# Prefix sums in nine tiles of 127 keys with a carry row, three graphs in flight, score rows through memory

**Profile.** The page is one execution under the profiler, slowest core; times in us unless marked ns, Lnnn a source line. Parts: engine busy times, 40 slices in busy tenths (PEclk is TensorE's granted clock), DMA queues, the critical chain, the costliest instruction groups (busy, mean ns, idle before and its releaser), DMA issues.

```text
span 2359.0 us, 32149 instructions
## 1 busy us (share of the span) xinstructions
PE 2160.9 (92%) x9456; PEld 1619.9 (69%) x9456; DVE 1400.0 (59%) x2799; ACT 1343.1 (57%) x2172; POOL 606.8 (26%) x799
## 2 busy tenths in 40 slices
PE   4779999898999999999999999999999998999865
PEld 3548677685867768686776858677685867768554
DVE  5327465574756657475665847557584755747455
ACT  1345575646556564656656565665656666465643
POOL 1131403224041331404133140413314041331400
PEclk6889999999999999999999999999999999999987
DMA  4261534525254362525436152543615354261521
GB/s 156 92 204 51 185 122 146 180 95 184 92 177 147 127 198 85 179 98 183 147 124 201 69 181 106 183 152 114 205 69 180 110 174 165 103 214 59 182 72 45
DMA packets 210684, 327.61 MB, mean 139 GB/s; under 512 B 35603, under 2 KB 118291, under 8 KB 210581
## 3 DMA queue, kind: packets, MB, share of 16 engines
q1 hardware_dynamic: 177812, 225.69, 29.3%
q0 software_dynamic: 32768, 100.88, 12.7%
HBM read 175.31 MB, written 151.20 MB: 138 GB/s over the span
## 4 chain that ended last, share of the span: by engine, by line
PE 75%; DMA 12%; issue 4%; DVE 4%; ACT 3%; SPq 1%; POOL 1%; POOLq 0%; ACTq 0%; DVEq 0%
PE ps L713 12%; PE ps L640 10%; PE ps L645 8%; PE ps L662 7%; PE ps L619 5%; PE ps L621 5%; PE ps L620 5%; PE ps L673 4%; DMA got<-sums,split_i 3%; DMA resid<-act_rows 3%; PE ps L703 3%; PE ps L653 2%; DMA sums<-s_out 2%; DMA out_dram<-y 2%; PE ps L582 2%
## 5 line engine op out<-in xcount | busy, mean ns | idle before, releaser
L713 PE MATMUL ps<-h,p 128*128 128x259 f32 x2048 | 463.5, 384 | 6.9 <-ACT p L844 5.0
L713 PEld LDWEIGHTS ps<-h,p 128*128 128x128 f32 x2048 | 389.5, 191 | 84.6 <-issue 23.9
L490 POOL DMA_INDIRECT sorted_rows<-hrow,rank_i x128 | 154.5, 1207 | 939.0 <-DVE rank_i L989 815.7
L1059 DVE SCALAR_TENSOR_TENSOR p<-alpha,key_rest,beta 128x512 f32<-128x512 f32 x256 | 189.0, 749 | 249.5 <-PE ps L713 212.4
L640 PE MATMUL ps<-h_sorted,steps 128*128 128x512 f32 x512 | 253.8, 605 | 13.1 <-POOL steps L508 13.0
L796 ACT ACTIVATE s_out<-ps 128x512 f32<-128x512 f32 x256 | 152.0, 594 | 162.3 <-PE ps L645 153.8
L662 PE MATMUL ps<-post,w_sb 128*128 128x256 f32 x1024 | 234.0, 382 | 1.3 <-DVE post L1019 1.3
L662 PEld LDWEIGHTS ps<-post,w_sb 128*128 128x128 f32 x1024 | 194.9, 191 | 31.4 <-DVE post L1019 4.6
L645 PE MATMUL ps<-s_out,ident 128*128 128x512 f32 x448 | 215.6, 592 | 0.0
L508 POOL TENSOR_SCALAR steps<-tri,e_key 128x128 f32<-128x128 f32 x256 | 110.0, 437 | 400.2 <-PE ps L640 211.5
L619 PE MATMUL ps<-wf_hi,act_hi 128*128 128x512 f32 x512 | 205.9, 402 | 0.0
(11 more groups left out here) (144 smaller groups left out, 3784.0 us busy)
## 6 DMA issues: line engine op xcount, KB each, us to landing
sums<-s_out SPq DMA_DIRECT2D x256, 256.0 KB, 3.1
h_sorted<-sorted_rows SPq DMA_DIRECT2D x64, 513.0 KB, 5.7
act_rows<-act_f SPq DMA_DIRECT2D x128, 256.0 KB, 2.0
resid<-act_rows SPq DMA_DIRECT2D x64, 512.0 KB, 5.7
x_in<-x_dram SPq DMA_DIRECT2D x32, 512.0 KB, 5.2
y<-x_dram SPq DMA_DIRECT2D x32, 512.0 KB, 4.4
out_dram<-y SPq DMA_DIRECT2D x32, 512.0 KB, 5.6
adj_in<-adj_dram SPq DMA_DIRECT2D x8, 512.0 KB, 3.3
```

What stands on the lines that cost most here:

```text
L713: last = pe.matmul(ps[:, q, 0:H2 + 1], p[:, n % RING, block_of(q)], h2[:, j, 0:H2 + 1], start=(j == 0), stop=(j == NT - 1))
L1059: dve.scalar_tensor_tensor(p[:, n % RING, :], alpha[:, nodes(h)], key_rest[:, j:j + 1], beta[:, nodes(h)], ALU.add, ALU.max).then_inc(p_to ...
```

**Starting point.**

| | before |
|---|---|
| time, median of 3 runs | 2352.57 us (2350.99 to 2358.63) |
| profiled execution, time / span | 2360.72 us / 2359.0 us |
| granted TensorE clock, mean of the span | 0.948 |
| TensorE matmul busy | 2160.9 us (92%) |
| TensorE weight loads busy (overlapped) | 1619.9 us (69%) |
| VectorE busy | 1400.0 us (59%) |
| ScalarE busy | 1343.1 us (57%) |
| GpSimd busy | 606.8 us (26%) |
| chain that ended last | TensorE 75%, DMA 12%, issue 4%, VectorE 4%, ScalarE 3% |

**Computes.**

```python
def _gat(inp, adj_mask, W, a):
    h = inp @ W
    f1, f2 = h @ a[:F_, 0], h @ a[F_:, 0]
    e = leaky_relu(f1[:, :, None] + f2[:, None, :], 0.2)
    if adj_mask is not None:
        e = where(adj_mask[None] > 0, e, -9e15)
    return elu(einsum('bij,bjf->bif', softmax(e, axis=2), h))

out = relu(x @ mlp1_w + mlp1_b)
out = elu(_gat(relu(out), None, W_fc, a_fc)) + out
out = relu(out @ mlp2_w + mlp2_b)
out = relu(elu(_gat(relu(out), adj, W_hand, a_hand)) + out)
return layernorm(x + out)
```

**Change tried.** Prefix sums run over nine tiles of 127 keys. Row 0 of a sorted tile is a carry row: ScalarE copies row 0 of the tile two before it out of its bank into it (`cr`), and the triangular matrix has a matching row of ones, so one matmul per tile remains (18 of them, two banks). The three rows that were spread by matmuls are turned by one transpose each (alpha and beta together), evicted, stored to memory and read back to all partitions. `hrow` has four buffers instead of eight, `s_out` six instead of four; `elu1`, `resid` and part of `y` are folded into `got`, `post` and `act2`. The transposes of `tr` use one bank, read after every one by `v`; `mlp2` shares a bank with `res`. The lists of steps are new, with steps up to three graphs back. The diff, cut:

```diff
...
+KP = 127
+NK = 9
+NP = 2 * NK
+PAD_KEY = -3.0e38
 RING = 6
+LEAP = 2
...
     "PE": """
...
+        tr:3:2 h:7:1 res:0:2 h2:0:2 h2:1:2 mlp2:2:2 mlp2:3:2 tr:4:2 xt:0:0 res:1:2 tr:5:2 h2:2:2 mlp2:4:2 mlp2:5:2
+        tr:6:2 h2:3:2 res:2:2 tr:7:2 h2:4:2 mlp2:6:2 mlp2:7:2 h2:5:2 preT:0:1 res:3:2 h2:6:2 h2:7:2 preT:1:1
+        preT:2:1 den:0:1 preT:3:1 lspr:0:2 preT:4:1 srow:0:2 preT:5:1 preT:6:1 mlp1:0:0 preT:7:1 preT:8:1 mlp1:1:0
+        preT:9:1 preT:10:1 mlp1:2:0 preT:11:1 preT:12:1 preT:13:1 preT:14:1 preT:15:1 preT:16:1 preT:17:1 mlp1:3:0
+        abt:0:2 xt:1:0 h:0:0 h:1:0 mlp1:4:0 mlp1:5:0 mlp1:6:0 mlp1:7:0 h:2:0 krow:0:0 krow:1:0 tr:0:1 frow:0:0 h:3:0
+        turn:0:0 att2:0:2 att2:1:2 att2:2:2 att2:3:2 att2:4:2 att2:5:2 att2:6:2 att2:7:2 h:4:0 att2:8:2 att2:9:2
+        att2:10:2 att2:11:2 att2:12:2 tr:1:1 h:5:0 att2:13:2 att2:14:2 att2:15:2 mlp2:0:1 tr:2:1 mlp2:1:1 h:6:0
...
     "ACT": """
...
+        ekeys:0:1 relu2:6:2 relu2:7:2 h2c:2:2 sev:0:1 act2n:3:2 cr:0:1 h2c:3:2 sev:1:1 cr:1:1 sev:2:1 denc:0:1
+        cr:2:1 cr:3:1 sev:3:1 sev:4:1 cr:4:1 src:0:2 cr:5:1 sev:5:1 sev:6:1 cr:6:1 relu:0:0 sev:7:1 cr:7:1 cr:8:1
+        sev:8:1 bexp:0:1 cr:9:1 sev:9:1 relu:1:0 sev:10:1 cr:10:1 sev:11:1 cr:11:1 sev:12:1 cr:12:1 cr:13:1 sev:13:1
+        cr:14:1 sev:14:1 cr:15:1 sev:15:1 sev:16:1 sev:17:1 acthi:0:0 acthi:1:0 abc:0:2 relu:2:0 relu:3:0 acthi:2:0
...
-            return (n // 2, 1) if n % 2 else (NT - 1 - n // 2, 0)
+            return (n // 2, 1) if n % 2 else (NK - 1 - n // 2, 0)
...
                     elif kind == "hs":
                         if n == 0:
-                            hold(scattered, T(128, 128, ahead))
-                        sp.dma_start(h_sorted[:, 2 * n:2 * n + 2, :], sorted_v[:, 2 * n:2 * n + 2, :])\
+                            for i in range(4):
+                                hold(scattered[i], T(32, 32, ahead))
+                        sp.dma_start(h_sorted[:, n, :], sorted_dram[n * KP:n * KP + P, :])\
                           .then_inc(sorted_loaded, 16)
...
-                        hold(sums_read, T(16, n + 1, ahead))
-                        sp.dma_start(sums_dram[k * P + m:(k + 1) * P + m, m * H:(m + 1) * H], s_out[:, n % 4, :])\
-                          .then_inc(s_stored[n % 4], 16)
+                            hold(w_ready1, T(8, 0, ahead))
+                        hold(sums_read, T(NP, n + 1, ahead))
+                        first = k * KP + m
+                        sp.dma_start(sums_dram[first:first + KP, m * H:(m + 1) * H], s_out[1:P, n % 6, :])\
+                          .then_inc(s_stored[n % 6], 16)
...
+                    elif kind == "abd":
+                        hold(ab_ready, T(1, 1, ahead))
+                        hold(ab_loaded, T(16, 0, ahead))
+                        sp.dma_start(row_dram[0:2, :].rearrange("s (t n) -> (s t) n", n=P), rows_out[0:2 * NT, :])\
+                          .then_inc(ab_stored, 16)
+                    elif kind == "abl":
+                        hold(ab_stored, T(16, 16, ahead))
+                        hold(p_top, T(16, 0, ahead))
+                        sp.dma_start(alpha_beta[:], row_dram[0:2, :].rearrange("(o s) n -> o (s n)", o=1)
+                                     .to_broadcast([P, 2 * N])).then_inc(ab_loaded, 16)
+                    elif kind == "srd":
+                        hold(seen_row_ready, T(1, 1, ahead))
+                        hold(seen_loaded, T(16, 0, ahead))
+                        sp.dma_start(row_dram[2:3, :].rearrange("s (t n) -> (s t) n", n=P), rows_out[0:NT, :])\
+                          .then_inc(seen_stored, 16)
+                    elif kind == "srl":
+                        hold(seen_stored, T(16, 16, ahead))
+                        hold(seen_set, T(8, 0, ahead))
+                        sp.dma_start(seen_row[:], row_dram[2:3, :].to_broadcast([P, N]))\
+                          .then_inc(seen_loaded, 16)
...
+            pool.memset(tri[0:1, 0:P], 1.0).then_inc(tables_set, 1)
+            pool.memset(tri[:, P:P + 1], 1.0).then_inc(tables_set, 1)
+            pool.memset(tri[0:1, 2 * P:4 * P], 0.0).then_inc(tables_set, 1)
...
+                    if kind == "keyc":
+                        wait(pool, f2_ready, T(1, 1, ahead))
+                        wait(pool, scattered[n % 4], T(32, 16 * (n // 4), ahead))
+                        pool.sem_inc(waited_pool)
+                        pool.tensor_scalar(hrow[:, n % 4, H:H + 1], f2_col[:, n:n + 1], 1.0, 1.0, ALU.mult, ALU.mult)\
+                            .then_inc(key_put, 1)
...
-                        if n >= 3:
-                            wait(pe, hrow_ready, T(8, n - 2, ahead))
+                        if n >= 2:
+                            wait(pe, hrow_ready, T(8, n - 1, ahead))
                         elif n == 0:
-                            wait(pe, post_ready, T(4, 0, ahead))
-                            wait(pe, act2_ready, T(8, 0, ahead))
-                        acc = ps[:, 4 + n % 3, :]
+                            wait(pe, sums_read, T(NP, 0, ahead))
+                        acc = ps[:, 4 + n % 2, :]
...
-                    elif kind in ("preT", "preC"):
+                    elif kind == "preT":
                         k, m = tile_sum(n)
-                        acc = ps[:, 4 + n % 3, :]
-                        if kind == "preT":
-                            wait(pe, step_ready, T(16, n + 1, ahead))
-                            if n >= 3:
-                                wait(pe, sums_read, T(16, n - 2, ahead))
-                            pe.matmul(acc, steps[:, n % 4, :], h_sorted[:, k, 0:H], start=True, stop=(n < 2))\
-                              .then_inc(tri_done, 1)
-                        else:
-                            wait(pe, sums_read, T(16, n - 1, ahead))
-                            edge = P - 1 if m else 0
-                            pe.matmul(acc, ident[:, edge:edge + 1].to_broadcast([P, P]), s_out[:, (n - 2) % 4, :],
-                                      start=False, stop=True).then_inc(rest_done, 1)
+                        wait(pe, step_ready, T(NP, n + 1, ahead))
+                        if n >= 2:
+                            wait(pe, sums_read, T(NP, n - 1, ahead))
+                            wait(pe, carry_put, T(NP - 2, n - 1, ahead))
+                        pe.matmul(ps[:, 4 + n % 2, :], steps[:, n % 3, :], h_sorted[:, k, 0:H], start=True, stop=True)\
+                          .then_inc(tri_done, 1)
                     elif kind == "tr":
                         wait(pe, r_ready, T(8, n + 1, ahead))
-                        if n >= 2:
-                            wait(pe, post_ready, T(4, n // 2, ahead))
+                        wait(pe, post_ready, T(8, n, ahead))
                         for f in range(KH):
-                            to = (f % 2) * 2 * P + (n % 2) * P
-                            last = pe.transpose(ps[:, 4 + f // 2, to:to + P], elu1[:, n % 4, block_of(f)], ident[:])
+                            last = pe.transpose(ps[:, 6, block_of(f)], got[:, n % 4, H + f * P:H + (f + 1) * P], ident[:])
                         last.then_inc(tr_done, 1)
...
                     elif kind == "mlp2":
                         q, o = n // 2, n % 2
                         if o == 0:
-                            wait(pe, post_ready, T(4, q + 1, ahead))
+                            wait(pe, post_ready, T(8, 2 * q + 2, ahead))
                             if q:
-                                wait(pe, act2_ready, T(8, 2 * q, ahead))
+                                wait(pe, res_ready, T(4, q, ahead))
+                            else:
+                                wait(pe, den_read, T(1, 1, ahead))
                         for k in range(KH):
-                            last = pe.matmul(ps[:, 6, o * 2 * P:(o + 1) * 2 * P], w2_sb[:, k, block_of(o)],
+                            last = pe.matmul(ps[:, 7, o * 2 * P:(o + 1) * 2 * P], w2_sb[:, k, block_of(o)],
                                              post[:, q % 2, k, :], start=(k == 0), stop=(k == KH - 1))
...
                     elif kind == "srow":
                         wait(pe, pos_ready, T(1, 1, ahead))
-                        for t in range(NT):
-                            last = pe.matmul(ps[:, 2 + t // TH, block_of(t % TH)],
-                                             key_pos[:, t:t + 1].to_broadcast([P, P]), ident[:], start=True, stop=True)
-                        last.then_inc(seen_row_done, 1)
-                    elif kind in ("aspr", "bspr"):
+                        pe.transpose(ps[0:NT, 2, 0:P], key_pos[:], ident[:]).then_inc(seen_row_done, 1)
+                    elif kind == "abt":
                         wait(pe, cols_ready, T(1, 1, ahead))
-                        col, bank, done = ((alpha_col, 2, alpha_done) if kind == "aspr" else (beta_col, 0, beta_done))
-                        if kind == "bspr" and here(b, ahead + 1):
-                            wait(pe, f_row_ready, T(1, 1, ahead + 1))
```

(160 more changed lines are left out.)

213 lines of the change are left out of this document (103 added, 110 removed).

**Estimate beforehand.** TensorE was taken to bound the kernel, busy 129.8 of 135 us. Removing about 15.4 us per graph, 246 us in all, gave 2106 us; giving back 54 us for stalls made 2160 us, range 2080 to 2270.

**Outcome.** The kernel now needs 116.8% more time.

| | before | after |
|---|---|---|
| time, median of 4 runs | 2353.65 us (2350.99 to 2358.63) | 5105.06 us (5091.85 to 5109.35) |
| profiled execution, time / span | 2360.72 / 2359.0 us | 5091.85 / 5090.1 us |
| granted TensorE clock, mean | 0.948 | 0.682 |

The ratio is 2.1675, with a 95% interval from 2.1619 to 2.1731. The engines are busy about as long as before (TensorE 2203.0 us after 2160.9); in the rest of the span they stand still. These are parts 1 and 4 of the page of after: busy time with its share of the span, and the chain that ended last.

The account below looks back on a forecast made before the run.

Parts of the forecast that it names:

- a TensorE kept as full as it was: Whole kernel: about 15.4 us less work per graph, 246 us in all, giving 2106 us if TensorE's fullness stays unchanged.
- waits on ScalarE and on shared banks: Prefix tiles 11 to 17, some 2.5 us per graph; single transpose bank and second layer's bank, another 1 us; 54 us given back.
- The strongest way to end slower: Prefix tiles without overlap (+11 us), shared banks' chains (about 12 us): period grows some 7.6 us, about 2475 us; slower 0.08.
- the whole 15.4 us: TensorE, per graph: net work removed by dropped carry matmuls and spreads, less added tiles and transposes; 246 us in all.
- the 14 carry matmuls: TensorE, prefix tiles: fourteen matmuls per graph go, at 0.86 us each, saving 12.0 us.
- the three spreads: TensorE: three spreads of columns over 128 partitions become two small transposes, -5.3 us and about +0.3 us per graph.
- the two tiles: TensorE, prefix stage: two more tiles per graph, costing +1.7 us.
- The carry copy: ScalarE, beside the eviction in each of sixteen tiles: one row, priced like a copy of 4 partitions at 579 ns.
- three graphs in flight: Setup, fill and drain: little extra cost at the ends, since absent graphs' steps are skipped.
- the score rows' trip through memory: Score rows stored to memory and read back: should hide behind other graphs; no cost was given.

**Why the prediction was wrong: 127 rows do not spread over the DMA engines.**

**The main cause.** The prediction said 2160 us; the kernel took 5105 us. It counted what TensorE and ScalarE gain and pay, and took the stores of the prefix sums as they were. But a tile has 127 rows to store instead of 128, and such a store runs at 25 to 28 GB/s, about what one of sixteen DMA engines carries (6.6% of their time), and takes 10.0 us of SyncE's queue where the one of 128 rows took 0.32 us. Eighteen of them are 180 us for a graph whose whole period had been 138 us, and the next graph's `act_lo`, which shares memory with the rows being stored, waits until they have landed (2052.0 us in all). With only that store split into 112 and 15 rows the changed kernel took 2586.7 us; with both of its 127-row stores split, 2370.8 us. The other way round, the old kernel with its 128-row store sent as 127 and 1 rows took 4611 us, and as 112 and 16 rows 2371 us.

The Trainium skill, "DMA: Bandwidth & Descriptors", section "Why a DMA increments its semaphore by 16 and not by 1", states it: a transfer is split over the largest number of engines, up to 16, that divides the size of the slowest dimension on both sides, with "127 partitions" as its example of one engine. These runs agree: about 26 GB/s and 6.6% of sixteen engines' time at 127 rows, and no such hold at 112, 16 or 15.

**The step that failed** is a term that the sum left at nothing, without a reason: the stores of the prefix sums. The prediction reckoned 2106 us for a TensorE kept as full as it was and gave back 54 us for waits on ScalarE and on shared banks. TensorE could stay full only while those stores kept up, and the diff changed their shape. The trace of before had the number for the check, 256 stores of 128 rows, 3.1 us to landing, and the prediction did not price them again; they cost 180 us of queue a graph. The mean granted clock of 0.68, and the prefix matmuls of 894 ns instead of 605 ns, came along with the standing still.

**The strongest way to end slower** was put into the carry copies, which ScalarE makes between tiles, and the shared banks, at 2475 us. It was the wrong place: splitting two stores, with those copies and banks in place, takes 2734 us off. Its sum was also wrong: it sets 18 new tiles against the 30 matmuls of before (+11 us) and then takes off the whole 15.4 us, in which 10.3 us for those same matmuls are counted already. Added up once, the period grows by some 18 us, and the time would be about 2640 us.

**What was right.** TensorE's instructions fell from 9456 to 8336, 70 for a graph: just the 14 carry matmuls and the three spreads less the two tiles and two transposes. The carry copy was priced like the eviction, 594 ns; it took 571 ns. With both stores split TensorE waited 36.3 us for carry copies, 2.3 us a graph where the prediction had 2.5 us. That three graphs in flight cost little extra at the ends came out in sum: with both stores split the first five periods took 607.4 us instead of 695.2 us, and the drain behind the last graph's small turn 271.7 us instead of 181.6 us.

**What was too small, even with the stores mended.** The prediction gave back 3.4 us a graph for stalls. With both stores split, ten periods of the steady state average 140.8 us. From the 138.3 us of before, the 15.4 us of removed work would leave 122.9 us. TensorE's standing time grew from 5.5 to 14.9 us, by 9.4 us, and its busy time, 125.9 us, is 8.5 us more than 132.8 - 15.4 = 117.4 us, at a mean granted clock of 0.93 instead of 0.97. Together that is 17.9 us lost against 15.4 us won. Waits that the prediction did not name are among them: 53.6 us over the run for GpSimd's scaled matrices (13.0 us before), and 51.5 us for ScalarE's `act_f`, which itself stood 21.5 us for `act_lo` and so behind the stores. Nor did the score rows' trip through memory hide, as the prediction had it: VectorE stood 173.7 us for the `seen` row, though what that costs the kernel was not tried.

The period no longer seems to be set by the amount of TensorE's work. One graph's way through sort, sorted load, prefix tiles, store, gather and back into the buffers seems to set it. Putting VectorE's `xtlo` step, for which TensorE waits, ahead of its work on gathered rows gained nothing (2379 us). Putting GpSimd's last six scalings ahead of its gathers of row sums on top of that, which lets the gathers come 2.8 us later, cost 30 us (2409 us). That reading is argued from the traces, not shown, and which link would have to be cut stays open. One candidate is `got`, which now also holds what `elu1` held, so that the next gather waits for the transpose on TensorE (500.8 us in total on GpSimd with both stores split) instead of VectorE's `max` (168.3 us before); giving it a buffer back was not tried. Another is the memory that `s_out` and `act_lo` share; separating the two was not tried either.

**What to carry to other kernels.**

When a change alters the number of rows of a transfer, price the transfer again: keep the row count a multiple of 16, or split off a remainder, 112 and 15 instead of 127. Look at small transfers of the same shape too, since what stands behind one on the queue waits for it. And removing work from a full engine may pay only until the chain of one item through the other engines becomes the longer one, as seems to have happened here; add that chain up before counting the gain.

**What the hardware showed that was not expected.**

A store of 127 rows of 2 KB ran at 25 to 28 GB/s and took 10.0 us of its queue, one of 128 rows 0.32 us. A store of 127 x 9 runs of 8 bytes, 9 KB in all, was issued in 0.23 us but kept the next store on the same queue for 12.0 us; in 112 and 15 rows it did not. While VectorE ran `seen` (from 1207 us on, with both stores split), two of GpSimd's scalings took 2.5 us together, twice; just ahead of that, while VectorE stood, one took 0.37 us.
